# A GNN kernel's middle stage: relation coefficients from bfloat16 pieces, and the GRU on 512 nodes at a time with nodes along the free axis

### Which function is being tuned?

```python
# L0: messages of the edges are summed by type, then
agg = jnp.zeros_like(x).at[dst].add(msgs)        # msgs hold h @ W2[t] + b2[t], times a score
gi = agg @ w_ih.T + b_ih
gh = x @ w_hh.T + b_hh
r = jax.nn.sigmoid(gi[:, :Hd] + gh[:, :Hd])
z = jax.nn.sigmoid(gi[:, Hd:2 * Hd] + gh[:, Hd:2 * Hd])
n = jnp.tanh(gi[:, 2 * Hd:] + r * gh[:, 2 * Hd:])
x_new = (1.0 - z) * n + z * x
x_new = x_new + x
# ... layer norm with gamma and beta
# L2: coefficients of each edge
a = w_comp[etypes]                                # 64 relations, 8 bases
msg = a[:, 0:1] * (z @ weight[0]) + ...           # all eight bases
msg = msg * norm                                  # edge_weight1
```

### Which lines change?

The relation coefficients: `w_comp` is split into three bfloat16 pieces that add up to it. The one-hots become bfloat16, a matmul gives 24 sums for each edge instead of 8, and VectorE adds them by threes before it scales them. The relation numbers of all tiles are converted at once. The loop over groups is written out 208 times.

The GRU: four windows form a batch of 512 nodes, 13 batches with the last one half full. Data and state are transposed straight from where they lie, without staging copies, into two banks that ScalarE and VectorE empty in turn. The gates are computed with the weights stationary and 512 nodes moving, so the 128 features lie on the partitions, and the biases enter as per-partition operands of the activations and of one VectorE instruction. The result is transposed back and added to the state. The GRU's loop is written out as well.

```diff
+def each_group(stages, groups, ring):
+    lags = [lag for lag, _ in stages]
+    for k in range(min(lags), groups + max(lags)):
+        for lag, stage in stages:
+            if 0 <= k - lag < groups:
+                stage(k - lag, (k - lag) % ring)
...
-        relhot = s.sb("relhot", [RELS, 2, G, P])
+        pieces = s.sb("pieces", [RELS, BASES, 3], BF16)
+        rel = s.sb("rel", [P, TILES], BF16)
+        relhot = s.sb("relhot", [RELS, 2, G, P], BF16)
...
-            def store(g, slot, turn):
-
+            for g in range(GROUPS):
                 sp.wait_ge(q["coef_done"], g + 1)
-                sp.dma_start(D["coef"][:, ds(g * (G * BASES), G * BASES)],
-                             coef[:, slot % 2, :, :].rearrange("p g b -> p (g b)")).then_inc(coef_out[slot % 2], 16)
-
-            for_groups(sp, [(0, store)])
+                sp.dma_start(D["coef"][:, g * (G * BASES):(g + 1) * (G * BASES)],
+                             coef[:, g % 2, :, :].rearrange("p g b -> p (g b)")).then_inc(coef_out[g % 2], 16)
...
         @block.tensor
-                    m = pe.matmul(p_c[:, slot % 2, j * BASES:(j + 1) * BASES], relhot[:, slot % 2, j, :], comp[:, :], start=True, stop=True)
+                    m = pe.matmul(p_c[:, slot, j * n:(j + 1) * n], relhot[:, slot, j, :], pieces[:, :, :].rearrange("r b k -> r (b k)"),
+                                  start=True, stop=True)
...
-            for_groups(pe, [(0, relation_rows), (1, relation_coefs)])
+            each_group([(0, relation_rows), (1, relation_coefs)], GROUPS, 2)
...
+            def turn(b, u):
+
+                wait(pe, q["odd_out" if u % 2 else "even_out"], 3 * b + u // 2)
+                for n, w in enumerate(windows(b)):
+                    if u < TYPES:
+                        m = pe.transpose(p_t[:, u % 2, n * P:(n + 1) * P], acc[:, w, u, 0:H], K["ident"][:, :])
+                    elif u == TYPES:
+                        m = pe.transpose(p_t[:, u % 2, n * P:(n + 1) * P], hid[:, w, :], K["ident"][:, :])
+                    else:
+                        m = pe.transpose(p_t[0:TYPES, u % 2, n * P:(n + 1) * P], acc[:, w, :, H], K["ident"][:, :])
+                m.then_inc(q["turned"], 1)
+
+            def messages(b, t):
...
+                pe.matmul(p_a[:, 0:n], w2[:, t, :], sT[:, t, 0:n], start=(t == 0), stop=False)
...
+            def gates(b):
...
+                pe.matmul(p_g[:, 3, 0:n], wh[:, 2 * H:3 * H], h, start=True, stop=True)
+                pe.matmul(p_g[:, 0, 0:n], wh[:, 0:H], h, start=True, stop=False)
+                pe.matmul(p_g[:, 1, 0:n], wh[:, H:2 * H], h, start=True, stop=False)
+                pe.wait_ge(q["agg_out"], b + 1)
+                pe.matmul(p_g[:, 0, 0:n], wi[:, 0:H], a, start=False, stop=True).then_inc(q["gates"], 1)
+                pe.matmul(p_g[:, 1, 0:n], wi[:, H:2 * H], a, start=False, stop=True).then_inc(q["gates"], 1)
+                pe.matmul(p_g[:, 2, 0:n], wi[:, 2 * H:3 * H], a, start=True, stop=True).then_inc(q["gates"], 1)
+
+            def turn_back(b):
+                pe.wait_ge(q["result"], b + 1)
+                wait(pe, q["gru_done"], b)
+                for n, w in enumerate(windows(b)):
+                    m = pe.transpose(p_b[:, n * P:(n + 1) * P], out[:, n * P:(n + 1) * P], K["ident"][:, :])
+                m.then_inc(q["back"], 1)
+
+            for b in range(BATCHES):
+                turn(b, 0)
+                turn(b, 1)
+                for t in range(TYPES):
+                    messages(b, t)
+                    turn(b, t + 2)
+                message_bias(b)
+                if b:
+                    turn_back(b - 1)
+                gates(b)
+            turn_back(BATCHES - 1)
...
         @block.scalar
+            for b in range(BATCHES + 1):
+                if b < BATCHES:
+                    even(b, 0)
+                if b:
+                    candidate(b - 1)
+                if b < BATCHES:
+                    even(b, 2)
+                    even(b, 4)
+                    sums_out(b)
+                    reset_and_update(b)
...
         @block.vector
+            def coefficients(g, slot):
                 v.wait_ge(q["coef_sum"], g + 1)
-
-                wait(v, coef_out[slot % 2], (g - slot % 2) * 8)
-                v.tensor_tensor(coef[:, slot % 2, :, :], p_c[:, slot % 2, :].rearrange("p (g b) -> p g b", g=G),
-                                bcast_last(slots[:, ds(g * G, G), F_WEIGHT], BASES), ALU.mult).then_inc(q["coef_done"], 1)
+                wait(v, q["coef_done"], g)
+                v.tensor_reduce(mixed[:, :], p_c[:, slot, :].rearrange("p (n k) -> p n k", k=3), AX, ALU.add).then_inc(q["mixed"], 1)
+                v.wait_ge(q["mixed"], g + 1)
+                wait(v, coef_out[slot], (g - slot) * 8)
+                v.tensor_tensor(coef[:, slot, :, :], mixed[:, :].rearrange("p (g b) -> p g b", g=G),
+                                bcast_last(slots[:, g * G:(g + 1) * G, F_WEIGHT], BASES), ALU.mult).then_inc(q["coef_done"], 1)
...
+            for b in range(BATCHES + 1):
+                if b < BATCHES:
+                    odd(b, 1)
+                if b:
+                    result(b - 1)
+                if b < BATCHES:
+                    odd(b, 3)
+                    odd(b, 5)
+                if b:
+                    add(b - 1)
+                if b < BATCHES:
+                    argument(b)
```

More of the change, by code:

```diff
@@ L48 @@
 LAG0 = 3
+MANY = 4 * P
 REG_DVE, REG_PE, REG_SP = 32, 64, 96
@@ L874, in middle @@
     flat_region = region[:, :, :].rearrange("p b c -> p (b c)")
-    acc = flat_region[:, 0:NW * TYPES * SW].rearrange("p (w c) -> p w c", w=NW)
+    acc = flat_region[:, 0:NW * TYPES * SW].rearrange("p (w t c) -> p w t c", w=NW, t=TYPES)
     with Scope(nc, "mid") as s:
-        comp = s.sb("comp", [RELS, BASES])
-        rel = s.sb("rel", [P, 2, G, 1], BF16)
-        relhot = s.sb("relhot", [RELS, 2, G, P])
+        comp, rest = s.sb("comp", [RELS, BASES]), s.sb("rest", [RELS, BASES])
+        pieces = s.sb("pieces", [RELS, BASES, 3], BF16)
+        rel = s.sb("rel", [P, TILES], BF16)
+        relhot = s.sb("relhot", [RELS, 2, G, P], BF16)
+        mixed = s.sb("mixed", [P, G * BASES])
         coef = s.sb("coef", [P, 2, G, BASES])
@@ L892, in middle @@
         wi, wh = view(3 * H), view(3 * H)
[L893 to L900, removed]
+        bi, bh = view(3), view(3)
+        sT = view(TYPES * MANY, TYPES)
+        hT = view(2 * MANY, 2)
+        cT, aT = view(MANY, parts=TYPES), view(MANY)
+        r = view(MANY)
+        z_, arg, new, out = (s.sb(n, [P, MANY]) for n in ("update", "arg", "new", "out"))
         st = s.sb("st", [P, 3, NW])
@@ L905, in middle @@
         rows = flat_region[:, NW * H:NW * (H + HW)].rearrange("p (w c) -> p w c", w=NW)
[L906 to L913, removed]
+        p_t = s.ps("p_t", [P, 2, MANY])
+        p_a = s.ps("p_a", [P, MANY])
+        p_g = s.ps("p_g", [P, 4, MANY])
+        p_b = s.ps("p_b", [P, MANY])
+        p_r, p_c = p_t[0:RELS, :, :], p_g[:, 0:2, 0:G * BASES * 3]
+        q = {n: s.sem(n) for n in ("comp_in", "split", "rel_staged", "rel_row", "relhot_done", "coef_sum", "mixed", "coef_done",
+                                   "counted", "loaded", "biased", "turned", "even_out", "odd_out", "agg", "agg_out", "gates", "rz_done",
+                                   "arg", "tanh_done", "step", "result", "back", "gru_done",
                                    "cleared", "x_loaded", "dve", "centred", "squared", "ready", "rows_tanh", "rows_done", "stored", "degree", "root")}
@@ L918, in middle, with windows, width @@
         LOADS = 1 + 1 + 4
+        BATCHES = -(-NW // 4)
+        def windows(b):
+            return range(4 * b, min(4 * b + 4, NW))
+        def width(b):
+            return P * len(windows(b))
         @block.sync
@@ L927, in _ @@
             for t, n in ((bi, "L0_gnn_b_ih"), (bh, "L0_gnn_b_hh")):
-                sp.dma_start(t[:, :], A[n].rearrange("(a n) -> a n", a=1)).then_inc(q["loaded"], 16)
+                sp.dma_start(t, A[n].rearrange("(g p) -> p g", p=P), allow_slow_non_contiguous=True).then_inc(q["loaded"], 16)
             for j, n in enumerate(("L0_gnn_ln_gamma", "L0_gnn_ln_beta")):
@@ L958, in _, with relation_rows @@
         def _(pe):
-            pe.wait_ge(q["comp_in"], 16)
-            def relation_rows(g, slot, turn):
-                pe.wait_ge(q["rel_staged"], g + 1)
+            pe.wait_ge(q["rel_staged"], 1)
+            pe.wait_ge(q["split"], 1)
+            def relation_rows(g, slot):
                 wait(pe, q["relhot_done"], g - 1)
                 for j in range(G):
-                    m = pe.matmul(p_r[:, slot % 2, j * P:(j + 1) * P], rel[:, slot % 2, j, :].to_broadcast([P, RELS]), K["ident_b"][:, :],
+                    t = G * g + j
+                    m = pe.matmul(p_r[:, slot, j * P:(j + 1) * P], rel[:, t:t + 1].to_broadcast([P, RELS]), K["ident_b"][:, :],
@@ L967, in relation_rows, with relation_coefs @@
```

(155 more changed lines are left out.)

### What does the profiler show before the change?

One profiled execution on the slowest core, in us unless ns is written; L12 is line 12 of the kernel. 1 busy time (PEld: TensorE's weight loads), 2 busy tenths in 40 slices (PEclk: granted clock), 3 DMA queues, 4 the chain that ended last, 5 costly groups with the idle time before them and its releaser, 6 DMA issues. The chain is left out here.

```text
span 13366.1 us, 153123 instructions
## 1 busy us (share of the span) xinstructions
PE 6694.2 (50%) x36515; PEld 5496.0 (41%) x36516; DVE 5465.9 (41%) x19680; ACT 2494.7 (19%) x7971; POOL 6503.7 (49%) x6770
## 2 busy tenths in 40 slices
PE   5333575566665000987355548888533333333333
PEld 2111343556665000865244437888422222222222
DVE  7444368233332000321455555777533333333333
ACT  0000100222221000011155545777300000000000
POOL 3655100444333777000166634666466656665665
PEclk8666655777677555555566669999755555555555
DMA  0000000111111000000111127999411121122112
GB/s 27 2 2 2 25 26 3 34 31 29 27 26 20 1 1 1 6 2 0 33 44 44 44 51 291 325 324 325 133 46 45 46 45 46 46 46 46 46 46 48
DMA packets 390372, 797.87 MB, mean 60 GB/s; under 512 B 163641, under 2 KB 199938, under 8 KB 389762
## 3 DMA queue, kind: packets, MB, share of 16 engines
q0 software_dynamic: 302976, 715.02, 19.2%
q1 hardware_dynamic: 86850, 79.63, 1.8%
q10 hardware_dynamic: 320, 0.80, 0.0%
HBM read 729.05 MB, written 65.95 MB: 59 GB/s over the span
## 5 line engine op out<-in xcount | busy, mean ns | idle before, releaser
L155 POOL DMA_INDIRECT edge_rows<-tab,all_slots x3328 | 3261.8, 980 | 1690.6 <-issue 903.3
L1666 PE MATMUL edge_psum<-edge_rows,edge_onehot 128*128 128x128 f32 x4992 | 1196.1, 415 | 2423.4 <-DVE edge_onehot L1645 1785.3
L1666 PEld LDWEIGHTS edge_psum<-edge_rows,edge_onehot 128*128 128x128 f32 x4992 | 1031.0, 306 | 2588.3 <-DVE acc_acc L1655 1599.5
L786 POOL DMA_INDIRECT all_x<-tab_src,all_slots x832 | 788.8, 948 | 1998.3 <-SPq L777 908.8
L1655 DVE TENSOR_TENSOR acc_acc<-acc_acc,edge_psum 128x128 f32 x2496 | 716.2, 287 | 2469.5 <-remote 1994.9
L155 POOL DMA_INDIRECT edge_rows<-tab,edge_slots x832 | 819.4, 985 | 1702.3 <-DMA edge_slots<-slots_s 1249.2
L1535 PE MATMUL edge_p_m<-edge_rows,edge_onehot 128*128 128x128 f32 x9984 | 1178.1, 278 | 194.6 <-DVE edge_rows L1502 93.5
L1535 PEld LDWEIGHTS edge_p_m<-edge_rows,edge_onehot 128*128 128x128 f32 x9984 | 1138.1, 193 | 234.6 <-issue 182.2
L456 POOL DMA_INDIRECT slots_d<-all_slots,pro_row_d x782 | 753.5, 964 | 667.1 <-DVE pro_row_d L558 438.8
L1467 ACT ACTIVATE edge_rows<-edge_rows,edge_coef 128x128 f32<-128x128 f32 x3328 | 995.1, 387 | 371.3 <-DMA edge_rows<-tab,all_slots 348.3
L954 POOL DMA_INDIRECT slots_s<-acc_pays,acc_row_s x782 | 810.2, 1036 | 323.9 <-issue 258.4
(11 more groups left out here) (338 smaller groups left out, 11922.4 us busy)
## 6 DMA issues: line engine op xcount, KB each, us to landing
edge_rows<-tab,all_slots POOLq DMA_INDIRECT x3328
tab<-tab_o SPq DMA_DIRECT2D x50, 512.0 KB, 2.6
all_x<-tab_src,all_slots POOLq DMA_INDIRECT x832
edge_rows<-tab,edge_slots POOLq DMA_INDIRECT x832
tab_src<-all_x SPq DMA_DIRECT2D x50, 260.0 KB, 2.0
slots_d<-all_slots,pro_row_d POOLq DMA_INDIRECT x782
slots_s<-acc_pays,acc_row_s POOLq DMA_INDIRECT x782
tab<-acc_own SPq DMA_DIRECT2D x15, 640.0 KB, 3.6
```

The lines of the kernel that those rows point to most:

```text
L155: pool.indirect_dma_start(out=rows[:, slot, j, :], out_offset=None, in_=table[:, :], in_offset=bass.IndirectOffsetOnAxis(ap=index, axis=0) ...
L786: pool.indirect_dma_start(out=rows[:, (g % R0) * G + j, :], out_offset=None, in_=D["tab_src"][:, :], in_offset=bass.IndirectOffsetOnAxis(a ...
L1666: m = pe.matmul(psum[:, slot % 2, j * P:(j + 1) * P], onehot[:, slot % 2, j, :], rows[:, slot, j, :], start=True, stop=True)
```

### How long did it take before?

| | |
|---|---|
| median of 3 executions | 13366.31 us (13358.37 to 13395.14) |
| profiled execution, its own time | 13367.9 us |
| profiled execution, span of the trace | 13366.1 us |
| mean granted TensorE clock | 0.652 of full speed |
| TensorE busy (matmuls) | 6694.2 us, 50% of the span |
| VectorE, ScalarE, GpSimd busy | 41%, 19%, 49% |
| scatter by GpSimd in the middle stage | 782 indirect DMAs, the last at about 5383 us |

### What happened to the run time?

Change in run time: -5.4%.

The changed kernel took 12641.57 us, the median of 8 executions (12622.26 to 12667.84), against 13365.16 us of the kernel before beside it. The ratio is 0.9458, with a 95% interval of 0.9448 to 0.9469: 724 us faster, where 540 us were forecast, and under the lower end of the range.

A forecast was written before the change was run, and what follows sets the result against it. Coefficient groups were taken as bound by an earlier store's landing during the scatter and by TensorE after it, the GRU by TensorE's passes and clock. 13366 - 150 (coefficients) - 390 (GRU) = 12826 us, range 12720 to 12960.

The forecast's parts named there:

- all of it would reach the end: Middle stage: the next stage starts only when it has ended, so what is saved there shortens the whole kernel.
- the clock in the GRU: GRU: denser work raises the granted clock from 0.55; 280 us in place of 670 us, 390 us saved.
- the time of a group after the scatter: Coefficients after the scatter: 175 groups at 1.5 us instead of 2.37 us, VectorE the limit, 150 us saved.
- the groups done during the scatter: Coefficients while GpSimd scatters: the same 33 groups by 5383 us, about 33.6 us each before, no gain.
- the landing of an earlier store: Coefficients during the scatter: VectorE waits for this landing; the store and its two slots stay, so no gain.
- part of the way: GRU: the clock rises from 0.55 but not to full, 280 us for all batches, no clock figure given.
- my own sum: GRU: 28 transposes and 11 matmuls, 28 us a batch; 12.5 batches 350 us at clock 0.55, half at full clock.
- The strongest way to the other side: Unrolled instruction streams starve: at 6 us a group 175 groups lose 635 us, kernel about 13610 us; chance of slower 0.02.

### Why was the prediction wrong: right on the places, too small on both sizes?

The gain of 724 us has two causes that add up, as a run with each half alone shows. With the new coefficients and the old GRU the kernel took 13150 us beside 13384 us; with the new GRU and float32 coefficients it took 12889 us beside 13384 us. The traces give 228 us to the coefficients and 499 us to the GRU, where the clock that TensorE is granted went from 0.55 to 1.00. That both would be shorter, and that all of it would reach the end, was forecast. The sizes were not: 150 and 390 us. Three terms of the sum were too small: the clock in the GRU (109 us), the time of a group after the scatter (65 us), and the groups done during the scatter (put at no gain, worth some 20 us).

**The coefficients after the scatter.** It was forecast that the float32 products set the 2.37 us a group, that VectorE would be the limit next, and that a group would then take 1.5 us. The mechanism is shown: with the float32 products put back in the written-out loop a group took 2.36 us again, and the coefficients as long as before (1500.1 us against 1499.9). The size was off. The three VectorE instructions take 0.74, 0.24 and 0.19 us as listed, and I added gaps to them; in the trace the next one starts before the listed end of the one ahead, and a group begins every 1.04 us, 1.13 us with the waits for stores. For 175 groups that is 175 x (1.5 - 1.13) = 65 us more than forecast; with the some 20 us of the next point that is 85 us, where 78 us separate the measured 228 us from the forecast 150 us.

**The coefficients during the scatter.** This step was wrong in its reason. I took the wait before VectorE's product, whose releaser the trace does not name ("remote"), for the landing of an earlier store, and so expected the same 33 groups when the scatter ends, and no gain. But the pace fell from 33.6 to 22.4 us with the store and its two slots unchanged, and 51 groups were done instead of 34. What sets the pace is the number of TensorE instructions a group: with the four relation products simply done twice, 24 instructions instead of 16, a group took 33.6 us again. With one semaphore increment a group instead of two it stayed at 22.4 us, so increments are not what is counted. In each of these kernels 72 matmuls and 72 weight loads pass in 200 us of the scatter, two scatter DMAs to a matmul. The change halved the matmuls of the products (4 in place of 8 float32 passes), and so some 17 more groups fit; doing the rows twice cost 19.9 us, which is about what this is worth. Why TensorE's work becomes known at that pace beside GpSimd's scatter stays open.

On increments, the Trainium skill, page "TensorE: Matmul & The Clock Gate", section "The cost: per-tile semaphore tail", says that where each of several small matmuls increments a semaphore, the increments queue up one behind another, at about 26 ns each. No run here shows that figure; leaving one of two increments out did not change the 22.4 us, so it is not what acts here.

**The GRU.** I sized a batch of four windows at 28 us at the clock of before (0.55), half that at the full clock, and forecast 280 us for all by a clock raised part of the way. The batch takes 14.27 us, from one batch's first sigmoid to the next one's:

```profile
5600.00 0.69 ACT L1084 ACTIVATE all_x<-mid_p_g,all_x 128x512 f32<-128x512 f32 x1 [3.48 <-PE mid_p_g L1035]
...
5614.27 0.69 ACT L1084 ACTIVATE all_x<-mid_p_g,all_x 128x512 f32<-128x512 f32 x1 [3.47 <-PE mid_p_g L1035]
```

The clock is 1.00 (2.4 GHz) nearly from the first batch, and all take 184 us, near the 175 us that my own sum gives at the full clock. So the sum of passes was right; the term that was mis-sized is the clock, and no row of before was behind "part of the way". I expected the rise from denser work without saying what would make it denser. The 512 columns did not: the clock is 1.00 with 128 columns too. Two runs, one execution each, stand between the kernel before and the changed one. The first step changes several things together (layout, copies, biases, a written-out loop), the other two one thing each:

| GRU | granted clock | time |
|---|---|---|
| before: a window at a time, nodes on the partitions, TensorE stopping 3.3 us in each window for VectorE | 0.55 | 682.7 us |
| new layout, a window at a time, strictly window after window, TensorE stopping 1.86 us in each | 0.57 | 480.1 us |
| the same instructions, TensorE going on with the next window ahead of the elementwise part | 1.00 | 277.0 us |
| the same with four windows to a batch: the change | 1.00 | 183.6 us |

The layout (29 passes of 128 columns a window instead of 40, no bias matmuls, no staging copies) and what came with it gave 203 us, the order 203 us, and the width 93 us. The order does two things, with the same instructions in both runs. TensorE's idle time falls by 77 us, as the stop of 1.86 us in each window goes and short waits take a part of its place; its busy time falls by 126 us, with the clock at which two passes of 128 columns take 0.23 us in place of 0.42. So the sign that was missed stood in the trace before: in each window TensorE waited 166.2 / 50 = 3.3 us for VectorE to bring the next one, since VectorE did so only behind the elementwise part. I read the 72% of busy time, and not the one long stop that made up much of the rest. That this stop, and not something else in the old order, is what holds the clock down was not tested by itself.

The same page of the Trainium skill, in the section "Loop structure matters more than you think", says that the loop nest determines whether matmuls stay at the fast clock. The two runs that differ in order alone agree, with 0.57 and 1.00.

**The strongest way to the other side**, instruction streams that starve in the written-out loop at 6 us a group, did not come: after the scatter 88 groups ran in 100 us, with VectorE busy for 89 of the 100 us.

### What carries over to other kernels?

Where TensorE has a low granted clock at a high busy share, look for the one stop that returns in every step, and for the engine that can't yet give it the next step's data because it is finishing the last; software pipelining that removes the stop can be worth more through the clock than through the waits it saves (126 us beside 77 here). A wait with an unnamed releaser is not yet a cause: count what stands in each period, in two kernels with different periods, before giving it a name. Where listed durations on one engine overlap, sum the distances between starts, not the durations.

### What did the runs show of the hardware that was not expected?

While GpSimd issues scatter DMAs back to back (one in about 1.4 us), matmuls get through at one in 2.8 us: 72 with their weight loads in 200 us, in kernels with 8 or 12 of them a group, float32 or bfloat16, with one or two increments. They show in the trace as a short burst once a period, and what waits for them goes on much later. In the run with the rows done twice, TensorE's burst of products and rows is listed from 4588.92 to 4590.19 us, and again each 33.60 us. The sum on VectorE that starts at 4599.32 us uses the products of the burst one period before that one, which ended some 44 us ahead of it; the comparison at 4621.72 reads that earlier burst's rows, which ended some 65 us ahead. The mechanism was not found.

In the GRU with one window at a time the granted clock went from 0.57 to 1.00 by order alone, with the same instructions. In the slower of the two runs TensorE was busy for 74% of the time with a stop of 1.86 us in each window of 10.05 us; in the faster one it was busy for 81% of the time. Such a stop is not the only company of a low clock: in the coefficients of the kernel before, behind the scatter, with float32 products of 8 columns, TensorE is listed as busy for all of 100 us, and the clock is 0.50 (1.2 GHz). No run here tells why.

```profile
5400.00:5500.00 100.00, 100.00 (x510) 91.65 (x509) 39.43 (x85) 8.73 (x42) 0.00 (x0) 0.50 0.05 7
```
